# A graph layer with routed experts: adjacency chunks loaded in pairs

### What does this kernel compute?

```python
# x: 8192 x 128, adj: 8192 x 8192, float32
def gnn(X, A_hat, w, W_agg):
    agg = relu(matmul(matmul(A_hat, X), W_agg))
    s = sigmoid(w)[:, None]
    return s * agg + (1.0 - s) * X
def ffn(x, W1, b1, Wg, bg, Wd, bd):              # 8 experts, hidden 512
    H = gelu(x @ W1 + b1, approximate=False)
    probs = softmax(H @ Wg + bg)
    assign = argmax(probs)
    # each row: probs[assign] * (H @ Wd[assign] + bd[assign])
...
x = x + gnn(layernorm(x), adj, w, W_agg)
x = x + ffn(layernorm(x), W1, b1, Wg, bg, Wd, bd)
```

### What does the change do?

A transfer now carries two neighbouring chunks of a block, 1 MB, into two neighbouring places of the ring. It is issued once both places are free, and one semaphore for each pair of places reports it. The ring keeps its size, and the rows in memory and their order stay as they are.

```diff
+PAIR = 2
...
-        raw_in = [sem(f"raw_in{r}") for r in range(RAW)]
+        raw_in = [sem(f"raw_in{r}") for r in range(RAW // PAIR)]
...
             def load(t):
-                old = t - RAW
+
+                if t % PAIR:
+                    return
+                old = t + PAIR - 1 - RAW
                 if 0 <= old < CHUNKS:
                     sp.wait_ge(adj_mm, old + 1)
                 if old >= CHUNKS:
                     sp.wait_ge(adj_lo, old - CHUNKS + 1)
-                nc.sync.dma_start(raw[:, t % RAW], adj[t // CHUNKS, t % CHUNKS]).then_inc(raw_in[t % RAW], 16)
+                c = t % CHUNKS
+                nc.sync.dma_start(raw[:, t % RAW:t % RAW + PAIR],
+                                  adj[t // CHUNKS, c:c + PAIR].rearrange("c p j n -> p c j n")
+                                  ).then_inc(raw_in[t % RAW // PAIR], 16)
...
-                act.wait_ge(raw_in[t % RAW], 16 * (t // RAW + 1))
+                act.wait_ge(raw_in[t % RAW // PAIR], 16 * (t // RAW + 1))
...
-                    pe.wait_ge(raw_in[t % RAW], 16 * (t // RAW + 1))
+                    pe.wait_ge(raw_in[t % RAW // PAIR], 16 * (t // RAW + 1))
```

### What does the profiler show before the change?

The page is one execution under the profiler, slowest core; times in us unless marked ns, Lnnn a source line. Parts: engine busy times, 40 slices in busy tenths (PEclk is TensorE's granted clock), DMA queues, the critical chain, the costliest instruction groups (busy, mean ns, idle before and its releaser), DMA issues.

```text
span 1024.8 us, 14914 instructions
## 1 busy us (share of the span) xinstructions
PE 988.1 (96%) x4704; PEld 763.0 (74%) x4704; DVE 772.6 (75%) x1375; ACT 679.3 (66%) x856; POOL 289.2 (28%) x278
## 2 busy tenths in 40 slices
PE   6989999999999999999999999999999999898996
PEld 2447777777777777777777776778878778677996
DVE  4758797888788888888888889786967878356443
ACT  1237877777777777778777775876776776544442
POOL 7951012121212121212121212022232314056565
PEclk9999999999999999999999999999999999999999
DMA  9999989898989899989898988998897988453520
GB/s 355 369 355 375 345 307 374 303 373 296 377 302 367 304 360 315 368 301 377 298 372 304 368 298 316 373 336 314 300 334 260 334 319 300 148 144 101 142 79 26
DMA packets 100383, 307.15 MB, mean 300 GB/s; under 512 B 14114, under 2 KB 26789, under 8 KB 100307
## 3 DMA queue, kind: packets, MB, share of 16 engines
q1 hardware_dynamic: 92160, 289.84, 79.0%
q0 software_dynamic: 6560, 16.08, 4.2%
q10 hardware_dynamic: 1586, 0.29, 0.2%
HBM read 290.87 MB, written 16.33 MB: 300 GB/s over the span
## 4 chain that ended last, share of the span: by engine, by line
PE 72%; DVE 17%; ACT 4%; issue 3%; DMA 3%; POOL 1%; SPq 0%; DVEq 0%; POOLq 0%
PE agg L787 46%; DVE a_lo L571 10%; PE hb L818 9%; PE yb L898 6%; PE agg L798 5%; ACT a_hi L487 2%; DMA raw<-in_adj 2%; PE hb L853 2%; PE tb L831 2%; PE tb L808 1%; PE lb L862 1%; ACT rec L530 1%; DVE rec L708 1%; DVE st L697 1%; DVE rec L693 1%
## 5 line engine op out<-in xcount | busy, mean ns | idle before, releaser
L571 DVE TENSOR_TENSOR a_lo<-raw,a_hi 128x1024 fp32r<-128x1024 f32 x480 | 573.9, 1219 | 143.2 <-ACT a_hi L487 142.3
L487 ACT ACTIVATE a_hi<-raw 128x1024 fp32r<-128x1024 f32 x480 | 504.8, 1060 | 168.4 <-PE agg L787 95.1
L787 PE MATMUL agg<-a_hi,xw_hi 128*128 128x512 f32 x960 | 393.6, 410 | 5.2 <-DVE a_lo L571 4.8
L787 PE MATMUL agg<-a_hi,xw_lo 128*128 128x512 f32 x960 | 380.0, 396 | 0.0
L787 PE MATMUL agg<-a_lo,xw_hi 128*128 128x512 f32 x960 | 378.8, 395 | 0.0
L787 PEld LDWEIGHTS agg<-a_hi,xw_hi 128*128 128x128 f32 x960 | 181.1, 189 | 71.9 <-DVE a_lo L571 28.5
L787 PEld LDWEIGHTS agg<-a_hi,xw_lo 128*128 128x128 f32 x960 | 180.9, 188 | 45.2
L787 PEld LDWEIGHTS agg<-a_lo,xw_hi 128*128 128x128 f32 x960 | 181.3, 189 | 37.1
L461 POOL DMA_INDIRECT records<-rec,pos_b x64 | 99.9, 1561 | 199.3 <-DVE pos_b L747 184.7
L446 POOL TENSOR_TENSOR veps<-mv,eps 128x4 f32<-128x4 f32 x16 | 16.4, 1026 | 429.4 <-DVE mv L702 429.4
L563 ACT ACTIVATE eh<-hb,b1c 128x512 f32<-128x512 f32 x80 | 54.3, 686 | 53.9 <-PE hb L818 31.7
(11 more groups left out here) (129 smaller groups left out, 728.1 us busy)
## 6 DMA issues: line engine op xcount, KB each, us to landing
raw<-in_adj SPq DMA_DIRECT2D x512, 512.0 KB, 5.4
xb<-in_x SPq DMA_DIRECT2D x22, 256.0 KB, 5.5
recs<-records SPq DMA_DIRECT2D x40, 132.0 KB, 4.0
raw<-records SPq DMA_DIRECT2D x40, 132.0 KB, 2.1
recs<-in_x SPq DMA_DIRECT2D x10, 256.0 KB, 6.2
records<-zrec SPq DMA_DIRECT2D x16, 132.0 KB, 2.9
wd<-in_Wd POOLq DMA_DIRECT2D x4, 512.0 KB, 12.0
records<-rec,pos_b POOLq DMA_INDIRECT x64
```

The lines of the kernel that those rows point to most:

```text
L487: nc.scalar.activation(a_hi[:, t % RING], raw[:, t % RAW], ACT.Copy).then_inc(adj_hi, 1)
L571: nc.vector.tensor_tensor(a_lo[:, t % RING], raw[:, t % RAW], a_hi[:, t % RING].bitcast(F32), ALU.subtract).then_inc(adj_lo, 1)
L787: mm = nc.tensor.matmul(agg[B % 2][:], wt[:, j, :], a[:, t % RING, q, :], start=(j == 0 and n == 0), stop=(j == TILES - 1 and n == 2))
```

### How fast was the old version?

| what | value |
|---|---|
| median of 3 runs | 1027.16 us (1027.01 to 1027.2) |
| the profiled execution: time, span | 1026.68 us, 1024.8 us |
| granted clock, mean | 0.994 |
| busy PE, DVE, ACT, POOL | 96%, 75%, 66%, 28% |
| 26 to 51 us (first stage) | DMA share 1.00, 369 GB/s |
| 77 to 154 us | PE busy 76.76 of 77 us, DMA share 0.94, 342 GB/s |
| 615 to 692 us | PE busy 74.26 of 77 us, DMA share 0.94, 341 GB/s |
| 900 to 1025 us (experts alone) | DMA share 0.34, 97 GB/s |
| SyncE waits for `a_lo` before it issues a load | 581.9 us, 445 times |

### What happened to the run time?

Slower: a run takes 2.2% more time than it did.

| kernel | median us | lowest to highest | runs | ratio to before |
|---|---|---|---|---|
| before | 1027.18 | 1027.01 to 1028.16 | 4 | |
| the change | 1049.49 | 1047.02 to 1054.24 | 4 | 1.0221 (95% interval 1.0181 to 1.026) |

The change makes the kernel 22.3 us slower. Its four runs also spread over 7.2 us, those of the kernel before over 1.2 us (over 4.3 us in a larger set of 18). The profile is of the run of 1054.24 us, so its differences from before sum to 27.6 us of span (1052.4 - 1024.8), more than the 22.3 us of the medians.

A forecast was written before the change was run, and what follows sets the result against it. After its first stage TensorE was taken to bind the kernel, with stretches where VectorE's splitting binds. The sum was 1027.2 + 11 (stages after the first) + 2 (change of stages) = 1040 us, range 1026 to 1062.

The forecast's parts named there:

- TensorE, VectorE and the loads run at nearly the same pace, so the ring's slack matters: After the first stage, per chunk: TensorE's products 1.40 us, transfer 1.42 us, VectorE's subtraction 1.22 us beside other work.
- Holding time of a place against six chunks at 1.40 us each, 8.4 us: In the raw ring, a place needs 7.7 us before, which fits 8.4 us, and 10.1 us after, which doesn't.
- landing term: Part of the holding time: issue to landing grows by one chunk's transfer, 5.4 + 1.4 = 6.8 us.
- The stages after the first, 11 us: TensorE starves catching up after VectorE stretches: 0.3 us for about 3 ticks in 15 blocks, 13 us, less overlap 11.
- The change of stages, 2 us: The 8.3 us wait for the first chunk, on the chain, becomes a wait for two: 2 us more under contention.
- Fewer issues and completions are worth nothing: Removing 256 of 512 load issues was credited with nothing, since issues lie on no chain and no fewer bytes move.
- the strongest way to be faster is a quicker queue: Rival: fewer completions speed the queue, shrinking the 8.3 us wait and part of TensorE's 28.5 us: 1022 us; faster 0.13.

The follow-up runs named there:

- the late use of a pair alone: Kernel before, 512 KB transfers each issued once its own place is free, but both chunks of a pair used only once both have landed: 1043.1 us.
- the late issue alone: Kernel before, 512 KB transfers of a pair issued only once both places are free, each chunk used as soon as it has landed: 1031.2 us.

### Why was the prediction right, and which terms were off?

The main cause of the measured outcome: transfers in pairs hold each place of the six-chunk ring longer, from both sides (a load waits for two places to be free, a chunk is used only once two have landed), and six places have no room for that. ScalarE then waits for loads (182.3 us instead of 66.0 us, from 77 to 900 us) and is late for VectorE and TensorE. With these two waits put into the kernel before, the transfers left at 512 KB, it took 1062.2 us against 1027.7 us; with the change itself given two more places it took 1028.2 us.

- **Direction and size.** Forecast were 1040 us, 1026 to 1062, slower with a chance of 0.70. Measured were 1049.49 us, 22.3 us slower where 13 were summed.
- **TensorE, VectorE and the loads run at nearly the same pace, so the ring's slack matters.** This held. With single transfers and five places instead of six the kernel took 1044.2 us, with eight 1024.1 us.
- **Holding time of a place against six chunks at 1.40 us each, 8.4 us.** The comparison, 7.7 us before and 10.1 us after, pointed the right way, but its landing term was too large for the stages after the first. It added a chunk's transfer, 1.4 us, to the 5.4 us from issue to landing. From 77 to 880 us the quickest load did take 1.5 us more (4.7 instead of 3.2 us), but the median was 5.3 us at either size. With the landing left at 5.4 us the sum is 8.7 us, still above 8.4. The sum also had no price for each side by itself: with transfers of 512 KB the late use of a pair alone took 1043.1 us, the late issue alone 1031.2 us, and both together 1062.2 us. The two compound: 18.9 us one by one, 34.5 us together.
- **The stages after the first, 11 us.** This term was mis-sized: it measured 22.4 us in the profiled execution (whose span is 27.6 us longer than that of the profiled execution before, where the medians differ by 22.3 us), 1.5 us in each of 15 blocks on average, where 0.3 us for each of three ticks (a tick is the time of one chunk) had been set. Its place was too narrow. The step expected TensorE to starve for chunks while it catches up after a VectorE stretch, and to need no more in the ticks where it also does the hidden layer. Its waits for the subtraction did grow, from 28.5 to 42.0 us for the weight loads. But it lost time in the hidden layer as well: ScalarE, late because of its loads, made the gating product, which ends the hidden layer, wait: its weight loads in ten places (8.2 us together) and its matmuls in seven (4.0 us), where the kernel before has one of each (1.1 and 0.7 us).
- **The change of stages, 2 us.** Also mis-sized: block 0's product was copied out 5.7 us later (79.9 instead of 74.2 us). ScalarE's first rounding begins at 71.3 us instead of 64.8 us, and the wait for a load on the chain there grew from 8.3 to 11.7 us (from 70.15 us on, no longer for the same chunk). 2.5 us of it arose before, in the first stage, which the sum had left out: its last product began at 69.5 instead of 67.0 us. In that stage the landing did grow with the size, to 7.1 us at the median from 5.9 us (loads issued from 26 to 51 us), and TensorE was busy 24.12 us of the 25, where it had been busy for all of them.
- **Fewer issues and completions are worth nothing, and the strongest way to be faster is a quicker queue.** The first half failed for six places. With both waits in place one 1 MB transfer did better than two of 512 KB, 1049.5 against 1062.2 us, so the larger transfer is worth 12.7 us there, less than the 34.5 us of the waits. Whether fewer completions or a quicker queue is the reason stays open. The change has 4,099 packets fewer (96,284 instead of 100,383), 16 packets under 512 B for each transfer saved, and in one stretch of the chain the two transfers of a pair needed 5.8 and 7.0 us from the last subtraction to the landing of both (0.33 + 0.04 + 5.42 and 0.33 + 0.04 + 6.65), the single one 4.8 us in another. With eight places nothing of this shows: single transfers took 1024.1 us and pairs 1028.2 us.

The Trainium skill, "DMA: Bandwidth & Descriptors", section "Bandwidth", has the rule "Batch DMAs to ≥1 MiB for ≥75% of peak". The time at equal waits (1049.5 against 1062.2 us) agrees in direction, the rates don't: from 26 to 51 us the kernel before, whose loads overlap, moved 369 GB/s at 512 KB, the kernel with both waits 374 GB/s at 512 KB, and the change 354 GB/s at 1 MB. The measurement decides here: merging won no rate in that stretch.

### What carries over to other kernels?

A transfer that spans several places of a ring makes the ring coarser on both sides; before merging, compare the time that a place is held (wait for its neighbours, issue to landing, wait of the first for the last, use) with the number of places times the pace of the engine that binds. If the two lie within a tick of each other, as 7.7 and 8.4 us did here, merge only with more places. And look how long the engine that feeds the binding one waits for loads: here ScalarE waited 20 us with eight places, 66 us with six, 98 us with the late issue alone (3.5 us slower) and 159 to 188 us in the four kernels that lost 15 us or more, while transfers were still only 3% of the chain of the kernel with six single places. All this is one kernel; the numbers are its own.

### What did the runs show of the hardware?

- The time from issue to landing didn't follow the size in one way. From 77 to 880 us it was 3.2 us at least and 5.3 us at the median for 512 KB, 4.7 and 5.3 us for 1 MB. From 26 to 51 us, at a DMA share of 0.99 to 1.00, the medians were 5.9 and 7.1 us. That 512 KB loads wait behind one another in the median case would explain the first pair of medians; it is a reading, no run shows it alone.
- The spread of a kernel's runs isn't explained by the ring. The change spread over 7.2 us and the kernel with both waits over 7.5 us, but the late use alone over 3.1 us and five single places over 3.7 us, although transfers are 19% and 21% of their chains; the kernel before spread over 4.3 us in 18 runs. Of those 18 the runs at the highest granted clock were among the fastest (1026.2 to 1026.9 us at 0.994), those at the lowest among the slower (1028.8 and 1029.7 us at 0.989). In the change it didn't: its fastest run had the lowest clock (1047.02 us at 0.989), its slowest 0.991.
- With eight places the first stage moved 406 GB/s (26 to 51 us, single chunks) and 393 GB/s (pairs), where six places moved 369 and 354 GB/s. Five single places moved 378 GB/s, so the rate doesn't simply grow with the room.

Two rows of the last point, from the stretch of 26 to 51 us: single chunks in eight places, then pairs in eight places (columns: stretch, length, busy time and count of PE, PEld, DVE, ACT, POOL, granted clock, DMA share, GB/s).

```profile
26.00:51.00 25.00, 25.00 (x60) 11.03 (x59) 17.73 (x86) 5.54 (x9) 23.54 (x31) 1.00 1.03 406
```

```profile
26.00:51.00 25.00, 25.00 (x59) 11.04 (x59) 17.78 (x86) 5.56 (x9) 23.54 (x32) 1.00 1.02 393
```

TensorE was busy for all 25 us in both, so the higher rate didn't speed its matmuls in this stretch: their number is 60 and 59, as before (59). It filled the ring ahead of it, and the gain came afterwards: with single chunks in eight places TensorE was busy for all 26 us from 51 to 77 us, where it had been busy for 21.52 us.
